# Both ends of a two-layer graph network rebuilt: interleaved units, separate score bank, loads in parts

## The edit

The units of graphs 0 and 1 alternate at the start, and those of 13, 14 and 15 at the end; steps 4 to 13 keep the old order. The last graph's scores and sums use the bank p_hn in place of p_gat. The first adjacency comes in four loads of 256 KB with an edge step and two products for each, and the weights in three loads, in another order. The folds of the weights use the banks p_gat and p_nat, the third and the fold of `a` later than before. The residual x has two buffers. Each engine's order is written out at both ends.

```diff
-    UNITS = [(t - k, k) for t in range(B + LAYERS - 1) for k in (2, 1, 0) if 0 <= t - k < B]
+
+    UNITS = [(0, 0), (1, 0), (0, 1), (1, 1), (0, 2), (2, 0)]
+    UNITS += [(t - k, k) for t in range(3, B - 1) for k in (2, 1, 0)]
+    UNITS += [(B - 3, 2), (B - 1, 0), (B - 2, 1), (B - 1, 1), (B - 2, 2), (B - 1, 2)]
     PLACE = {unit: i for i, unit in enumerate(UNITS)}
     SPLITS = {unit: i for i, unit in enumerate([u for u in UNITS if u[1] < LAYERS - 1])}
 
-    def has(g):
-        return 0 <= g < B
+
+    TURNS = [(0, 0), (1, 0), (0, 1), (1, 1), (0, 2), (2, 0), (2, 1), (1, 2), (3, 0)]
+    TURNS += [turn for t in range(4, 14) for turn in ((t - 1, 1), (t - 2, 2), (t, 0))]
+    TURNS += [(13, 1), (12, 2), (14, 0), (15, 0), (13, 2), (14, 1), (15, 1), (14, 2), (15, 2)]
+    TURN_PLACE = {unit: i for i, unit in enumerate(TURNS)}
 
...
+        FOLD_BANK = [p_gat, p_nat, p_gat]
...
+        def gat_bank(b):
+            return p_hn if b == B - 1 else p_gat
...
+            def load_first_adj(s):
+                sp.dma_start(adj_in[:, s, :], adj[0][:, s, :]).then_inc(first_adj_in[s], 16)
+
             def load_adj(g):
-                if g >= 1:
-                    sp.wait_ge(edge_made, g)
+                if g == 1:
+                    sp.wait_ge(first_edge_made, NT)
+                else:
+                    sp.wait_ge(edge_made, g - 1)
                 sp.dma_start(adj_in[:, :, :], adj[g]).then_inc(adj_loaded, 16)
 
             def load_x_res(b):
-                if b >= 1:
-                    sp.wait_ge(y1_made, b)
-                sp.dma_start(x_res[:, :, :], x[b]).then_inc(x_res_in, 16)
+                if b >= 2:
+                    sp.wait_ge(y1_made, b - 1)
+                sp.dma_start(x_res[b % 2][:, :, :], x[b]).then_inc(x_res_in[b % 2], 16)
 
...
+            load_x(0)
+            load_first_adj(0)
+            load_first_adj(1)
+            load_first_adj(2)
+            load_first_adj(3)
             load_xT(0)
-            load_x(0)
-            load_adj(0)
-            for t in range(B + LAG + 3):
+            load_xT(1)
+            load_x(1)
+            load_adj(1)
+            load_x(2)
+            load_x_res(0)
+            load_xT(2)
+            load_xT(3)
...
+            load_adjT(12)
+            store(9)
+            load_x(15)
+            load_x_res(13)
+            load_adjT(13)
+            load_adjT(14)
+            load_x_res(14)
+            load_adjT(15)
+            store(10)
+            store(11)
+            load_x_res(15)
+            store(12)
+            store(13)
+            store(14)
+            store(15)
...
             def add_elu(b):
                 g = attention(b)
                 pool.wait_ge(elu_made, b + 1)
+                if b >= 2:
+                    pool.wait_ge(out_made, b - 1)
...
+            def fold_weights(k):
+                if k == 0:
+                    pe.wait_ge(w_in, 16)
+                if k == 2:
+                    pe.wait_ge(wc_lo_made, 1)
+                nc.tensor.matmul(FOLD_BANK[k][:, 0:GATES * D], w_all[:, W0 + k * D:W0 + (k + 1) * D],
                                  w_all[:, WIH:WIH + GATES * D], start=True, stop=True).then_inc(folded, 1)
 
-            def fold_a(dst):
+            def fold_a():
+                pe.wait_ge(gw_in, 16)
                 pe.wait_ge(a_wide_made, 2)
+                pe.wait_ge(wc_lo_made, LAYERS)
                 for w in range(2):
-                    last = nc.tensor.matmul(dst[:, w * D:(w + 1) * D], a_wide[:, w, :], w_all[:, GWT:GWT + D],
+                    last = nc.tensor.matmul(p_gat[:, w * D:(w + 1) * D], a_wide[:, w, :], w_all[:, GWT:GWT + D],
                                             start=True, stop=True)
                 last.then_inc(folded, 1)
+
+            def aggregate_first(s):
+                if s == 0:
+                    pe.wait_ge(x_hi_made, 1)
+                    pe.wait_ge(x_lo_made, 1)
+                pe.wait_ge(first_edge_made, s + 1)
+                for part in (nat_lo, nat_hi):
+                    last = nc.tensor.matmul(p_agg[:, :], part[0][:, s * P:(s + 1) * P], edge[0][:, s, :],
+                                            start=(s == 0 and part is nat_lo), stop=(s == NT - 1 and part is nat_hi))
+                if s == NT - 1:
+                    last.then_inc(agg_done, 1)
 
...
             def state_ready(g, k):
+                if g == 0:
+                    pe.wait_ge(whh_lo_made, 1)
...
+            def nat_free(g, k):
+                place = TURN_PLACE[g, k]
+                if place == 0:
+                    pe.wait_ge(wc_lo_made, 2)
+                elif TURNS[place - 1][1] == 2:
+                    pe.wait_ge(y1_made, TURNS[place - 1][0] + 1)
+                else:
+                    pe.wait_ge(nat_hi_made, SPLITS[TURNS[place - 1]] + 1)
+                    pe.wait_ge(nat_lo_made, SPLITS[TURNS[place - 1]] + 1)
+
             def turn_h(g, k):
                 pe.wait_ge(h_made, PLACE[g, k] + 1)
-                if k == 0 and has(g - 2):
-                    pe.wait_ge(y1_made, g - 1)
-                elif SPLITS[g, k] >= 1:
-                    pe.wait_ge(nat_hi_made, SPLITS[g, k])
-                    pe.wait_ge(nat_lo_made, SPLITS[g, k])
+                nat_free(g, k)
                 turn(p_nat, hT[g % RING][(k + 1) % 2]).then_inc(nat_turned, 1)
 
             def turn_h3(b):
                 pe.wait_ge(h_made, PLACE[b, 2] + 1)
-                if has(b + 1):
-                    pe.wait_ge(nat_hi_made, SPLITS[b + 1, 1] + 1)
-                    pe.wait_ge(nat_lo_made, SPLITS[b + 1, 1] + 1)
-                else:
-                    pe.wait_ge(y1_made, b)
+                nat_free(b, 2)
                 turn(p_nat, hT[b % RING][1]).then_inc(h3_turned, 1)
 
             def spread_s1(b):
                 g = attention(b)
                 pe.wait_ge(s12_made, b + 1)
-                if b >= 1:
+                if 1 <= b < B - 1:
                     pe.wait_ge(elu_made, b)
                 for s in range(NT):
-                    last = nc.tensor.transpose(p_gat[:, s * P:(s + 1) * P],
+                    last = nc.tensor.transpose(gat_bank(b)[:, s * P:(s + 1) * P],
                                                g.s12[:, 0, s:s + 1].broadcast_to([P, P]), ident[:, :])
...
-            fold_weights(0, p_gat)
-            fold_weights(1, p_nat)
-            fold_weights(2, p_in[1])
...
+            fold_weights(0)
+            fold_weights(1)
+            aggregate_first(0)
+            aggregate_first(1)
+            aggregate_first(2)
+            aggregate_first(3)
+            fold_weights(2)
+            hidden_r(0, 0)
+            hidden_n(0, 0)
+            message_r(0, 0)
+            hidden_n(1, 0)
+            message_n(0, 0)
+            hidden_z(0, 0)
+            hidden_r(1, 0)
+            message_z(0, 0)
+            aggregate(1, 0)
+            hidden_z(1, 0)
+            fold_a()
+            turn_h(0, 0)
+            message_r(1, 0)
+            message_n(1, 0)
+            message_z(1, 0)
+            aggregate(0, 1)
+            hidden_n(0, 1)
+            hidden_z(0, 1)
+            hidden_r(0, 1)
+            turn_h(1, 0)
+            message_r(0, 1)
+            message_n(0, 1)
+            message_z(0, 1)
+            aggregate(1, 1)
+            hidden_z(1, 1)
+            hidden_r(1, 1)
+            hidden_n(1, 1)
+            turn_h(0, 1)
+            message_n(1, 1)
+            message_z(1, 1)
+            message_r(1, 1)
+            aggregate(0, 2)
+            hidden_z(0, 2)
+            hidden_r(0, 2)
+            hidden_n(0, 2)
+            message_r(0, 2)
+            message_z(0, 2)
+            message_n(0, 2)
+            aggregate(2, 0)
+            hidden_r(2, 0)
+            turn_h(1, 1)
+            hidden_n(2, 0)
+            message_r(2, 0)
+            hidden_z(2, 0)
+            message_n(2, 0)
+            turn_h3(0)
...
+            message_r(14, 2)
+            spread_s1(13)
+            hidden_z(14, 2)
+            message_n(14, 2)
+            message_z(14, 2)
+            aggregate(15, 2)
+            hidden_n(15, 2)
+            hidden_z(15, 2)
+            hidden_r(15, 2)
+            message_r(15, 2)
+            message_z(15, 2)
+            message_n(15, 2)
+            turn_h3(14)
+            attend(13)
+            times_w(13)
+            turn_h3(15)
+            spread_s1(14)
+            spread_s1(15)
+            attend(14)
+            times_w(14)
+            attend(15)
+            times_w(15)
...
-            act.dma_start(w_all[:, :], weights).then_inc(w_in, 16)
+            act.dma_start(w_all[:, WHH:GWT], weights[:, WHH:GWT]).then_inc(whh_in, 16)
+            act.dma_start(w_all[:, W0:WHH], weights[:, W0:WHH]).then_inc(w_in, 16)
             act.dma_start(cols[:, :], cols_in).then_inc(cols_loaded, 16)
+            act.dma_start(w_all[:, GWT:GW + D], weights[:, GWT:GW + D]).then_inc(gw_in, 16)
...
+            high_x(0)
+            fold_high(0)
             high_xT(0)
```

(414 more changed lines are left out.)

641 lines of the change are left out of this document (396 added, 245 removed).

## What the kernel has to compute

```python
A = (adj != 0).astype(x.dtype)          # GRU3: three rounds, h starts as x
for i in range(3):
    m = einsum('bnd,de->bne', h, weight[i])
    aggr = einsum('bst,bsd->btd', A, m)
    gi = aggr @ w_ih.T + b_ih
    gh = h @ w_hh.T + b_hh
    r, z = sigmoid(i_r + h_r), sigmoid(i_z + h_z)
    n = tanh(i_n + r * h_n)
    h = (1 - z) * n + z * h
...
h = einsum('bnf,fo->bno', x, W)         # GAT
e = leaky_relu((h @ a1)[:, :, None] + (h @ a2)[:, None, :], 0.2)
att = softmax(where(adj > 0, e, -9e15), axis=1)
return elu(einsum('bij,bjo->bio', att, h))
```

## Baseline

| | us |
|---|---|
| time, median of 3 | 459.49 (458.45 to 460.79) |
| the profiled execution's own time / its span | 460.46 / 458.6 |
| TensorE (PE) busy over the span | 407.2 |
| VectorE (DVE) / ScalarE (ACT) / GpSimd (POOL) busy | 377.2 / 359.8 / 222.0 |
| PE idle from 0 to 30 us | 13.4 |
| PE idle from 30 to 85 us | 3.1 |
| PE idle from 85 to 380 us | 0.0 |
| PE idle from 380 to 410 us | 4.1 |
| PE idle from 410 us to the end | 30.8 |

### Its profile

The page is one execution under the profiler, slowest core; times in us unless marked ns, Lnnn a source line. Parts: engine busy times, 40 slices in busy tenths (PEclk is TensorE's granted clock), DMA queues, the critical chain, the costliest instruction groups (busy, mean ns, idle before and its releaser), DMA issues.

```text
span 458.6 us, 6515 instructions
## 1 busy us (share of the span) xinstructions
PE 407.2 (89%) x1770; PEld 305.6 (67%) x1770; DVE 377.2 (82%) x831; ACT 359.8 (78%) x710; POOL 222.0 (48%) x249
## 2 busy tenths in 40 slices
PE   3779989999999999999999999999999999684360
PEld 1557767777878777787878787878787878461120
DVE  3427698999999999999999999999999989774501
ACT  4326568798989899898989898989898988865532
POOL 3031323455657482929292938465565735342422
PEclk9969999999999999999999999999999999895757
DMA  5612333342435152616161525334340404030000
GB/s 223 229 46 94 137 130 123 118 135 116 162 104 172 54 200 57 219 46 229 47 209 56 180 86 150 127 123 155 115 162 0 138 2 137 0 139 20 4 23 23
DMA packets 14147, 51.47 MB, mean 112 GB/s; under 512 B 1696, under 2 KB 1696, under 8 KB 10016
## 3 DMA queue, kind: packets, MB, share of 16 engines
q1 hardware_dynamic: 13824, 50.34, 32.2%
q10 hardware_dynamic: 288, 0.73, 0.4%
HBM read 46.86 MB, written 4.19 MB: 111 GB/s over the span
## 4 chain that ended last, share of the span: by engine, by line
PE 85%; ACT 5%; DVE 4%; POOL 2%; issue 1%; DMA 1%; ACTq 0%; POOLq 0%; DVEq 0%
PE p_agg L379 20%; PE p_gat L472 14%; PE p_r L348 5%; PE p_r L349 5%; PE p_r L350 5%; PE p_z L350 5%; PE p_z L348 5%; PE p_nat L436 5%; PE p_z L349 5%; PE p_gat L480 3%; PE p_hn L350 2%; PE p_hn L349 2%; PE p_hn L348 2%; PE p_in L348 2%; PE p_in L349 2%; PE p_in L350 2%
## 5 line engine op out<-in xcount | busy, mean ns | idle before, releaser
L297 POOL TENSOR_TENSOR x_div<-x,inv_sum 128x512 f32<-128x512 f32 x16 | 17.6, 1098 | 140.1 <-DVE inv_sum L834 140.1
L379 PE MATMUL p_agg<-edge,nat_lo 128*128 128x512 f32 x192 | 78.9, 411 | 3.5 <-ACT nat_hi L602 2.2
L472 PE MATMUL p_gat<-prob,x_div 128*128 128x512 f32 x128 | 64.2, 649 | 15.2 <-POOL x_div L297 15.2
L379 PE MATMUL p_agg<-edge,nat_hi 128*128 128x512 f32 x192 | 77.2, 402 | 0.0
L320 POOL TENSOR_TENSOR hT_lo<-hT,hT_hi 128x512 fp32r<-128x512 f32 x32 | 41.0, 1281 | 40.9 <-ACT hT_hi L597 40.9
L472 PEld LDWEIGHTS p_gat<-prob,x_div 128*128 128x128 f32 x128 | 26.5, 210 | 44.1 <-issue 26.8
L828 DVE CUSTOM_DVE_ANT_0 prob<-prob,off 128x512 f32<-128x512 f32 x64 | 51.2, 802 | 0.7 <-ACT prob L628 0.7
L287 POOL TENSOR_TENSOR prod<-y,wa_mid 128x1024 f32<-128x1024 f32 x16 | 38.3, 2392 | 23.5 <-DVE y L786 23.5
L569 ACT ACTIVATE agg_hi<-p_agg 128x512 fp32r<-128x512 f32 x48 | 28.8, 600 | 22.7 <-PE p_agg L379 20.9
L634 ACT ACTIVATE prob<-prob,neg_max 128x512 f32<-128x512 f32 x64 | 46.1, 724 | 0.0
L379 PEld LDWEIGHTS p_agg<-edge,nat_lo 128*128 128x128 f32 x192 | 37.1, 193 | 13.3 <-ACT nat_hi L602 3.0
(11 more groups left out here) (105 smaller groups left out, 1123.6 us busy)
## 6 DMA issues: line engine op xcount, KB each, us to landing
adj_in<-in_adj SPq DMA_DIRECT2D x16, 1024.0 KB, 4.7
adjT_in<-in_adjT SPq DMA_DIRECT2D x16, 1024.0 KB, 5.5
hT<-in_xT SPq DMA_DIRECT2D x16, 256.0 KB, 2.6
x_nat<-in_x SPq DMA_DIRECT2D x16, 256.0 KB, 2.7
x_res<-in_x SPq DMA_DIRECT2D x16, 256.0 KB, 2.6
out<-out_nat SPq DMA_DIRECT2D x16, 256.0 KB, 5.7
w_all<-in_weights ACTq DMA_DIRECT2D x1, 704.0 KB, 4.9
cols<-in_cols ACTq DMA_DIRECT2D x1, 4.0 KB, 6.1
```

What stands on the lines that cost most here:

```text
L379: last = nc.tensor.matmul(p_agg[:, :], part[g % RING][:, s * D:(s + 1) * D], edge[g % RING][:, s, :], start=(s == 0 and part is nat_lo), s ...
L472: last = nc.tensor.matmul(p_gat[:, :], g.x1_div[:, j, :], g.prob[:, j, :], start=(j == 0), stop=(j == NT - 1))
```

## On the chip

New time over old: 0.9435, so faster.

The changed kernel takes 433.47 us (median of 4 runs, 432.44 to 433.65), beside 458.97 us before: a ratio of 0.9435 with a 95% interval of 0.9401 to 0.947, or 25.5 us less. In the profiled execution (432.44 us, span 430.6 us) TensorE is busy for 399.5 us in place of 407.2 and idle for 31.1 in place of 51.4. Of the 28.0 us between the two profiled spans (the medians lie 25.5 apart) 20.3 us are idle time, and 7.7 us are the same 1770 TensorE instructions run faster, at a mean granted clock of 0.977 in place of 0.952. No work was taken away.

What follows compares the result with a forecast made beforehand. TensorE was taken to bound the middle, so only idle and slow-clock time at the ends could go: 459.5 - 8 (start) - 14 (end: 10 + 5 less about 1) gives 437.5 us, stated as 437, between 428 and 447.

Steps and rivals of the forecast that it cites:

- At the start, 8 us: Start of the kernel: earlier first aggregation, and graph 1's unit filling graph 0's elementwise chain, take away about 8 us.
- The first aggregation 3 us earlier by the adjacency in parts: Start of the kernel: loading the adjacency in parts lets the first aggregation start about 3 us earlier.
- At the end, 10 us from the earlier last turn: End: the last graph's turn, held behind graph 14's sum until 425.68 us, comes earlier and gives 10 us.
- 5 us from the idle before 410 us and the later place of graph 13's sum: End: less TensorE idle before 410 us and graph 13's sum placed later together give 5 us.
- 1 us for the crowded tiles: End: ScalarE's now crowded leaky and exponential tiles cost less than about 1 us of the gain.
- A bank of its own for the last graph: End: with alternating units it lets the last two attentions overlap; no size of its own, within the end's 14 us.
- The other side: Both ends: written orders let engines block each other, lost overlap costs more than is won, about 464 us; slower 0.04.

## Afterwards

### Why the prediction was right on the whole and too small at both ends

The prediction was 437 us, between 428 and 447; the measured time is 433.47. The main cause of the gain is that TensorE, which bounds the middle (busy for 254.97 of 255 us from 85 to 340), no longer stands idle, and slow afterwards, at the two ends, because the work of another graph stands where one graph's serial chain ran alone. With the new start alone, the end in the old order, the kernel took 449.72 us, 9.5 us less than before; the other 16.3 us came with the new end. The terms below are read from the spans of two profiled executions, 458.6 and 430.6 us. They add up to 28.0 us where the prediction's add up to 22.

- *At the start, 8 us: 3 from an earlier first aggregation, 5 of idle and 2 of slow clock, less 2 of new short waits.* It was 10.9 us by the first weighted sum of an attention (85.22 to 74.29 us); in four more kernels with the same start it lies between 73.88 and 75.12 us. The idle time up to that mark fell from 16.4 to 9.5 us: 8.4 us of waits in the first 45 us are gone, and 3.0 are new, 1.2 us ahead of a product that waits for the first hn step and 1.8 more for the first weights. The busy time, for the same products, fell from 68.8 to 64.8 us, at a granted clock of 0.94 and then 1.00. The slow clock had been put at 2 us and gave back 4.0.
- *The first aggregation 3 us earlier by the adjacency in parts.* This step failed. The aggregation started 1.5 us earlier (11.19 to 9.66). With adjacency and weights loaded whole again it started at 10.21 us, and the kernel took 433.55 us, no longer than in parts. The first edge step in parts was done at 7.36 us, but TensorE's order has two folds of the weights ahead of the aggregation, and their weights came at 7.54 us in parts, 5.77 whole; so the folds held TensorE until 9.66 us. That the start as a whole still came out above its sum is luck in this respect: the clock gave 2 us more than was put down, and made up for the 1.5 us missed here. What is left as the start's gain is the order of the units, with that of the setup steps, which were not run apart.
- *At the end, 10 us from the earlier last turn.* The way from the last product to that turn shrank by 8.8 us. The prediction had the last state ready some 10 us ahead of the turn; the VectorE step that makes it ended at 416.88 us (416.19 + 0.69), 8.8 us ahead of the turn at 425.68. With the turn put back behind the sum of graph 14, and what hangs on it, the kernel took 447.06 us, 13.6 us more (at most 1.6 of them from that run's own order of the steps).
- *5 us from the idle before 410 us and the later place of graph 13's sum.* This is the term that was mis-sized: 10.1 us. Between the first weighted sum and the last product TensorE's idle time fell from 4.1 to 0.1 us, as the wait for a new state is gone, and its busy time from 321.4 to 315.4 us. The sum and the product with W behind it (4.36 + 0.89 us) now stand behind the last unit, where TensorE waited anyway; so do a turn and a spread of graph 14, 0.44 us each. Both causes had been named, but the move of the sum is worth about as much by itself as was set down for the two. With the old order of the last units the kernel took 442.27 us, 8.8 us more.
- *1 us for the crowded tiles.* 1.8 us: from the last turn to the end it takes 34.7 us in place of 32.9, though the second sum is 3.2 us shorter. That sum was to stay at the slow clock, at 6.66 us, and took 3.45. So the crowding is nearer to 5 us (an estimate, 1.8 + 3.2), and the term looks right only because two misses cancel. It isn't ScalarE's alone: from 400 to 410 us VectorE is busy for 9.68 and ScalarE for 9.13 us.
- *A bank of its own for the last graph.* The prediction named it beside the order without a price. With the scores back in the shared bank the kernel took 443.77 us, 10.3 us more: the spread of graph 15's scores then waits for graph 14's ELU, from 402.59 to 415.68 us. So bank, early turn and order are not three separate gains: undone singly they cost 10.3, 13.6 and 8.8 us, undone together 16.3 us. The overlap of the last two attentions needs both the bank and the early turn: without the one or the other the last two sums start 17.8 and 20.2 us apart, with both 7.8. It doesn't need the new order: with the old order of the last units, bank and early turn kept, the second sum still ran close behind the first and took 3.45 us.
- *The other side, a block of one engine by another, at about 464 us (a figure that no sum of the prediction gives).* It didn't come: no wait of TensorE at the ends is longer than 3.9 us, apart from that for the first weights.

What stays open is how much a better order could still take from the last 34.7 us, whether the first aggregation ahead of the folds would gain anything, and what the second residual buffer and the new order of the setup steps are worth; none of these was tried alone.

### What to carry to other kernels

In a pipeline whose middle is full, read the ends by themselves: put another item's unit behind each serial chain, and count a slow clock after each idle stretch as a second price of it. Resources that are shared in turn, a bank or a place in an engine's order, are priced by undoing them one at a time, and their prices don't add up where one overlap needs several of them: here the bank and the early turn cost 10.3 and 13.6 us undone singly, and bring 7.4 us together in the old order of units. Before loading in parts, look at what stands ahead of the first part's user in its engine's order: here two folds, whose weights came later, held TensorE for 2.3 us after the first part was ready.

### What the runs showed of the hardware

An instruction on two elements of a partition can take over a microsecond on VectorE. With the first adjacency and the weights loaded whole (timeline, VectorE, then GpSimd):

```profile
15.77 0.15 DVE L1353 TENSOR_SCALAR half_b<-cols 128x1 f32<-128x1 f32 x1
15.89 1.21 DVE L1355 TENSOR_SCALAR half_b<-both_b 128x2 f32<-128x2 f32 x1
```

```profile
15.79 1.28 POOL L370 TENSOR_TENSOR hT_lo<-hT,hT_hi 128x512 fp32r<-128x512 f32 x1 [6.02 <-ACT hT_hi L830]
```

The 128x2 step starts while GpSimd subtracts in SBUF, and both end at about 17.1 us. In the change the sum of the bias columns, 128x2 too, did the same (15.03 to 16.05 us, beside a GpSimd subtraction from 14.73 to 16.02), and it held up the first hn step, so that TensorE waited 1.2 us. With the loads whole that sum started at 15.70 us, 0.09 us ahead of the subtraction, and took 0.15 us. The Trainium skill, page "SBUF — State Buffer", section "Who interferes with whom", states that VectorE and GpSimd share a port pair as an exclusive lock: when a VectorE instruction runs in a two-port mode, or has two inputs in SBUF while GpSimd reads there, the second to issue is blocked until the first is done. The trace agrees: the sum has two inputs in SBUF, and the 128x2 step shown took 0.17 us in the change, where no GpSimd instruction ran, but 1.21 us beside one, with which it ends. In which mode that step ran no run here shows.

In the changed kernel the second of the last two sums, 7.8 us behind the first, ran at full clock. The granted clock was 0.57 from 400 to 406.5 us, with TensorE busy for 1.11 us, 0.64 from 406.5 to 413, with 5.98 of 6.5 us busy, and 1.00, the upper of the clock's two levels, from 413 to 418; the two sums took 6.00 and 3.45 us. In the kernel before, the last two sums came after waits of 8.25 and 6.92 us and took 6.27 and 6.66 us, at a granted clock of 0.60 and 0.56.
